# The last ten steps of an attention and expert kernel: tiles and units in other places, low halves on other engines, low terms of a product last

### What is the reference?

```python
def reference(x, W_pack, W_o, conv_k, conv_v, router_w, w1, w2, w3):
    xn = layernorm(x)
    # attention: 16 query heads, 8 key/value heads, head size 128, window of 128 keys
    q, k, v = split(xn @ W_pack)
    q, k = rope(q), rope(k)
    k, v = causal_conv2(k, conv_k), causal_conv2(v, conv_v)
    probs = softmax(where(mask, q @ k.T / sqrt(128), lowest))
    attention = (probs @ v).reshape(...) @ W_o
    # experts: all 8 are computed, the gates keep the 4 best of each token
    gates = normalised_top4(softmax(xn @ router_w))
    h1 = silu(einsum('th,ehi->eti', xn, w1))
    h2 = silu(einsum('eti,eij->etj', h1, w2))
    out_e = einsum('etj,ejh->eth', h2, w3)
    return x + attention + einsum('eth,te->th', out_e, gates)
```

### What was edited?

`TAIL` places four pieces anew: output tiles 2, 5 and 6, and the hidden unit of chunk 0, which moves to the head of its step. In `attend`, `project_out` and the first tile of an output group, the products with the low half of the factor made last come last, behind a wait of their own; the products ahead of them wait for the high half alone. For the last two units DVE makes the low half of the probabilities (`low_probs`) in place of GpSimd. In the last steps, DVE makes the low half of an odd hidden unit at the head of the next step, GpSimd that of an even one after the next step's `low_probs`, and DVE adds the last tile of a step after `unfold`.

```diff
--- before.py
+++ after.py
@@ -278,16 +278,17 @@
 
         LAST = EXPERTS - 1
         TAIL = {55: [None, None, ("y", LAST, 0), ("y", LAST, 1)],
-                56: [None, None, ("y", LAST, 2), None],
+                56: [None, None, None, ("y", LAST, 2)],
                 57: [None, None, ("y", LAST, 3), None],
-                58: [None, None, ("h", 2, LAST, 1, 0), None],
+                58: [("h", 2, LAST, 1, 0), None, None, None],
                 59: [None, None, ("h", 2, LAST, 1, 1), None],
                 60: [None, None, ("h", 2, LAST, 1, 2), None],
                 61: [None, None, ("h", 2, LAST, 1, 3), None],
-                62: [None, None, ("y", LAST, 4), None],
-                63: [None, None, ("y", LAST, 5), ("y", LAST, 6)],
+                62: [None, None, ("y", LAST, 4), ("y", LAST, 5)],
+                63: [None, None, ("y", LAST, 6), None],
                 64: [None, None, ("y", LAST, 7), None]}
         FIRST_TAIL = min(TAIL)
+        LAST_PROBS = UNITS - 2
 
         def mixture(g, i):
 
@@ -550,12 +551,14 @@
 
                 if is_number(u) and u == 0:
                     pe.wait_ge(lt_done, HALVES)
-                wait(pe, ptlo_done, u + 1)
+                wait(pe, pthi_done, u + 1)
                 wait(pe, vlo_done, 2 * g + i * P // HALF + 1)
                 wait(pe, olo_done, u)
-                terms = [(a, b, kt) for kt in ((0, 1) if i else (1,))
-                         for a, b in ((v_hi, pt_hi), (v_hi, pt_lo), (v_lo, pt_hi))]
+                tiles = (0, 1) if i else (1,)
+                terms = [(a, pt_hi, kt) for kt in tiles for a in (v_hi, v_lo)] + [(v_hi, pt_lo, kt) for kt in tiles]
                 for n, (a, b, kt) in enumerate(terms):
+                    if n == 2 * len(tiles):
+                        wait(pe, ptlo_done, u + 1)
                     last = nc.tensor.matmul(o_ps[:, 0:GROUP * P], a[:, i - 1 + kt, :],
                                             b[:, kt * GROUP * P:(kt + 1) * GROUP * P],
                                             start=n == 0, stop=n == len(terms) - 1)
@@ -564,11 +567,13 @@
             def project_out(g, i, u):
 
                 wait(pe, wolo_done, g + 1)
-                wait(pe, olo_done, u + 1)
+                wait(pe, ohi_done, u + 1)
                 wait(pe, acc_done, u)
-                terms = [(a, b, h) for h in range(GROUP)
-                         for a, b in ((ot_hi, wo_hi), (ot_hi, wo_lo), (ot_lo, wo_hi))]
+                terms = [(ot_hi, b, h) for h in range(GROUP) for b in (wo_hi, wo_lo)]
+                terms += [(ot_lo, wo_hi, h) for h in range(GROUP)]
                 for n, (a, b, h) in enumerate(terms):
+                    if n == 2 * GROUP:
+                        wait(pe, olo_done, u + 1)
                     last = nc.tensor.matmul(wo_ps[:, 0:HIDDEN], a[:, i % 2, h * P:(h + 1) * P], b[:, h, :],
                                             start=n == 0, stop=n == len(terms) - 1)
                 last.then_inc(wo_mm, 1)
@@ -620,9 +625,15 @@
                     last_chunk = is_number(e) and e == EXPERTS - 1 and tile >= TILES // 2
                     wait(pe, silu_done, first + (2 if last_chunk else 3) * IC - 2 + t)
                 toks = slice(t * P, (t + 1) * P)
-                terms = [(a, b, k) for k in range(IC) for a, b in ((h2_hi, w3_hi), (h2_hi, w3_lo), (h2_lo, w3_hi))]
+                if t == 0:
+                    terms = [(h2_hi, b, k) for k in range(IC) for b in (w3_hi, w3_lo)]
+                    terms += [(h2_lo, w3_hi, k) for k in range(IC)]
+                else:
+                    terms = [(a, b, k) for k in range(IC) for a, b in ((h2_hi, w3_hi), (h2_hi, w3_lo), (h2_lo, w3_hi))]
                 for n, (a, b, k) in enumerate(terms):
-                    if t == 0 and n % 3 == 0:
+                    if t == 0 and n < 2 * IC and n % 2 == 0:
+                        wait(pe, hhi_done, 2 * quarter_no + IC + k + 1)
+                    if t == 0 and n >= 2 * IC:
                         wait(pe, hlo_done[k % 2], quarter_no + IC // 2 + k // 2 + 1)
                     last = nc.tensor.matmul(y_banks[t][:, 0:HIDDEN], a[:, k, toks], b[:, k, :],
                                             start=n == 0, stop=n == len(terms) - 1)
@@ -1095,6 +1106,11 @@
                                         key_sides[:, tiles, :].unsqueeze(2).to_broadcast(shape),
                                         ALU.mult).then_inc(unfolded, 1)
 
+            def low_probs(i, u):
+                wait(dve, pthi_done, u + 1)
+                nc.vector.tensor_tensor(pt_lo[:, :], pt[:, :], pt_hi[:, :].bitcast(F32),
+                                        ALU.subtract).then_inc(ptlo_done, 1)
+
             def silu(unit):
 
                 _, layer, e, half, c = unit
@@ -1134,16 +1150,23 @@
                 rotated = part_exists(pg) and PARTS[p][0] != V_SLOT
                 if rotated:
                     by_cos(pg, p)
+                if alone(*step_before(g, i)):
+                    for unit in deferred(g, i):
+                        low_unit(unit)
                 _, i1, u1 = unit_at(g, i, -2)
                 if unit_exists(u1):
                     high_out(i1, u1)
                 _, i3, u3 = unit_at(g, i, -3)
                 if unit_exists(u3):
                     add_out(g, i, i3, u3)
+                ga, ia, ua = unit_at(g, i, -1)
+                if unit_exists(ua) and ua >= LAST_PROBS:
+                    low_probs(ia, ua)
                 if unit_exists(u1):
                     low_out(i1, u1)
-                for unit in deferred(g, i):
-                    low_unit(unit)
+                if not alone(*step_before(g, i)):
+                    for unit in deferred(g, i):
+                        low_unit(unit)
                 piece(0)
                 g2, i2, u2 = unit_at(g, i, 2)
                 if unit_exists(u2):
@@ -1175,9 +1198,12 @@
                     gate()
                 for unit in hidden_units(g, i)[:-1]:
                     low_unit(unit)
-                piece(3)
+                if not alone(g, i):
+                    piece(3)
                 if unit_exists(u0):
                     unfold(g0, i0, u0)
+                if alone(g, i):
+                    piece(3)
 
             steps(dve, step)
 
@@ -1258,18 +1284,21 @@
                 if part_exists(pg) and PARTS[p][0] != V_SLOT:
                     by_sin(pg, p)
                 g0, i0, u0 = unit_at(g, i, -1)
-                if unit_exists(u0):
+                if unit_exists(u0) and u0 < LAST_PROBS:
                     low_probs(g0, i0, u0)
+                if alone(*step_before(g, i)):
+                    for unit in hidden_units(*step_before(g, i)):
+                        if unit[4] % 2 == 0:
+                            low_unit(unit)
                 for hg, hp in split_parts(g, i):
                     low_part(hg, hp)
                 for refill in refills(g, i):
                     low_weights(*refill)
                 even = [unit for unit in hidden_units(g, i) if unit[4] % 2 == 0]
                 if alone(g, i):
-                    even = [None] + even
+                    even = []
                 for unit in even[:1]:
-                    if unit:
-                        low_unit(unit)
+                    low_unit(unit)
                 _, i2, u2 = unit_at(g, i, 2)
                 if unit_exists(u2):
                     normalise(i2, u2)
```

### What does the profiler show before the change?

How to read it: one execution, slowest core, us unless ns; L and a number is a source line. 1 busy time by engine, 2 the same in 40 slices (tenths; PEclk the granted TensorE clock), 3 DMA queues, 4 the chain that set the end, 5 groups by cost and what they waited for, 6 DMA issues and landing times.

```text
span 645.0 us, 11220 instructions
## 1 busy us (share of the span) xinstructions
PE 623.3 (97%) x3704; PEld 548.6 (85%) x3704; DVE 480.6 (75%) x906; ACT 419.5 (65%) x956; POOL 477.2 (74%) x396
## 2 busy tenths in 40 slices
PE   6889999999999999999999999999999999999786
PEld 6567888898988989898898989889898988988776
DVE  6658677875887778786778758877787867887774
ACT  4656676766767666767767667676667677675640
POOL 2495869867897878868698678978778786976641
PEclk8899999999999999999999999999999999999999
DMA  8311011102011021100121020110211000000000
GB/s 268 131 67 34 34 49 67 34 1 67 17 66 34 2 77 37 69 2 34 50 66 33 1 67 17 67 33 2 74 37 71 1 2 18 1 1 1 9 26 33
DMA packets 23192, 27.31 MB, mean 42 GB/s; under 512 B 1888, under 2 KB 16736, under 8 KB 23136
## 3 DMA queue, kind: packets, MB, share of 16 engines
q1 hardware_dynamic: 23136, 26.60, 12.2%
HBM read 25.55 MB, written 1.05 MB: 41 GB/s over the span
## 4 chain that ended last, share of the span: by engine, by line
PE 82%; DVE 7%; issue 4%; ACT 4%; POOL 1%; DMA 1%; SPq 1%; POOLq 0%; DVEq 0%; ACTq 0%
PE h_ps L599 13%; PE h_ps L601 12%; PE h_ps L600 12%; PE part_ps L509 12%; PE wo_ps L572 6%; PE y_ps L627 6%; PE o_ps L559 6%; PE h_ps L627 6%; PE s_ps L524 2%; PE s_ps L523 2%; PE s_ps L522 2%; PE pt_ps L546 2%; DMA w_raw<-in_L_ffn_w 1%; PE pt_ps L533 1%; POOL w_lo L1206 1%
## 5 line engine op out<-in xcount | busy, mean ns | idle before, releaser
L1102 DVE SCALAR_TENSOR_TENSOR unit_sb<-unit_sb,h_ps 128x512 f32<-128x512 f32 x128 | 87.5, 684 | 95.2 <-ACT unit_sb L815 95.1
L1253 POOL TENSOR_TENSOR h_lo<-unit_sb,h_hi 128x512 fp32r<-128x512 f32 x64 | 87.1, 1361 | 46.1 <-ACT h_hi L822 46.1
L822 ACT CAST h_hi<-unit_sb 128x512 fp32r<-128x512 f32 x128 | 79.7, 623 | 61.1 <-DVE unit_sb L1102 59.6
L1245 POOL TENSOR_TENSOR pt_lo<-pt,pt_hi 128x512 fp32r<-128x512 f32 (+1 forms) x64 | 81.9, 1280 | 30.3 <-ACT pt_hi L794 30.3
L599 PE MATMUL h_ps<-h_hi,w_hi 128*128 128x512 f32 x256 | 101.3, 396 | 2.6 <-POOL w_lo L1206 2.6
L786 ACT ACTIVATE st<-st,low 128x128 f32<-128x128 f32 x128 | 50.4, 396 | 77.9 <-DVE low L1033 77.9
L601 PE MATMUL h_ps<-h_hi,w_lo 128*128 128x512 f32 x256 | 100.2, 391 | 0.0
L600 PE MATMUL h_ps<-h_lo,w_hi 128*128 128x512 f32 x256 | 100.2, 391 | 0.0
L815 ACT ACTIVATE unit_sb<-h_ps 128x512 f32<-128x512 f32 x128 | 76.1, 595 | 31.6 <-PE h_ps L601 30.2
L1206 POOL TENSOR_TENSOR w_lo<-w_raw,w_hi 128x512 fp32r<-128x512 f32 x64 | 95.7, 1510 | 1.3 <-ACT w_hi L705 0.8
L1221 POOL TENSOR_TENSOR rot_sin<-swapped,sin_sb 128x512 f32<-128x512 f32 x48 | 62.8, 1308 | 36.1 <-ACT swapped L752 36.1
(11 more groups left out here) (146 smaller groups left out, 1898.1 us busy)
## 6 DMA issues: line engine op xcount, KB each, us to landing
w_raw<-in_L_ffn_w SPq DMA_DIRECT2D x16, 512.0 KB, 3.3
w_raw<-in_L_ffn_w SPq DMA_DIRECT2D x8, 1024.0 KB, 5.0
wa_raw<-in_L_attn_W_pack SPq DMA_DIRECT2D x16, 128.0 KB, 2.5
wa_raw<-in_L_attn_W_pack SPq DMA_DIRECT2D x8, 256.0 KB, 2.7
wo_raw<-in_L_attn_W_o SPq DMA_DIRECT2D x8, 256.0 KB, 2.6
acc<-in_L_attn_hidden SPq DMA_DIRECT2D x4, 256.0 KB, 4.5
out<-acc SPq DMA_DIRECT2D x8, 128.0 KB, 1.7
cos_sb<-in_cos SPq DMA_DIRECT2D x1, 512.0 KB, 6.0
```

What stands on the lines that cost most here:

```text
L822: nc.scalar.copy(halves_of(layer)[0][:, c, :], unit_sb[:, c % 2, :]).then_inc(hhi_done, 1)
L1102: nc.vector.scalar_tensor_tensor(unit_sb[:, c % 2, :], unit_sb[:, c % 2, :], 1.0, h_ps[c % 2][:, :], ALU.add, ALU.mult).then_inc(silu_done, 1)
L1245: nc.gpsimd.tensor_tensor(pt_lo[:, cols], pt[:, cols], pt_hi[:, cols].bitcast(F32), ALU.subtract).then_inc(ptlo_done, 1)
L1253: nc.gpsimd.tensor_tensor(lo[:, c, :], unit_sb[:, c % 2, :], hi[:, c, :].bitcast(F32), ALU.subtract).then_inc(hlo_done[0], 1)
```

### How fast was the old version?

| | |
|---|---|
| time, median of 3 runs | 647.12 us (645.65 to 648.17) |
| the profiled execution's own time | 647.13 us |
| its span in the profile | 645.0 us |
| TensorE (PE) busy | 623.3 us, 97% |
| DVE busy | 480.6 us, 75% |
| ACT busy | 419.5 us, 65% |
| GpSimd (POOL) busy | 477.2 us, 74% |
| TensorE in the stretch 500 to 580 us | 80.0 us of 80 |
| TensorE in the stretch 580 to 645 us | 53.8 us of 65 |

### What was expected?

TensorE sets the pace until 584 us, then waits on the softmax chain of DVE, ACT and GpSimd; 8.2 us of waits less 3.2 remaining gives 5.0, so 647.1 becomes 642.1 us, between 639.9 and 645.0.

### Did it help?

The edit hardly moved the run time (-0.35%).

| | before | after |
|---|---|---|
| time, median of 20 runs each | 646.49 us (644.63 to 648.17) | 644.23 us (642.68 to 645.27) |
| the profiled execution's own time | 647.13 us | 644.62 us |
| its span | 645.0 us | 642.5 us |
| first product of the last expert's output tile 0 to the end of DVE's last add | 57.91 us | 55.80 us |

The ratio is 0.9965, with an interval of 0.9955 to 0.9976: 0.35% faster, 2.3 us, where 5.0 were forecast. In the profiled executions 2.1 us of the 2.5 lie between the two events of the last line, in the stretch that `TAIL` and the new order on DVE and GpSimd act on. Ahead of it the execution after was 0.8 us shorter, 0.7 of it in a wait for a first transfer (1.7 us in place of 2.4), and behind it 0.4 longer.

A forecast was written before the change was run, and what follows sets the result against it.

The forecast's parts named there:

- The forecast that 2.1 us go: Step 58: TensorE's 2.1 us wait for the unfold before the value transposes goes, the hidden unit's 2.8 us running ahead.
- The forecast of 1.6 us for the new wait: Step 56: with output tile 2 moved, the projection still starts at rot, its wait growing from 0.2 to about 1.8 us.
- The forecast that nearly all of the 3.5 us for `pt_lo` go: Last ten steps: high terms cover about 0.5 us of each wait, output tiles follow late transposes, DVE replaces GpSimd for two units.
- The forecast that 1.0 of the 1.5 us for `h_lo` stays: Last hidden unit: about 1.0 of 1.5 us stays, its high half coming late once TensorE arrives earlier.
- The forecast that 0.4 of the 0.9 us at the end stays: Wait for the last ot_lo: about 0.4 of 0.9 us stays, since only the two low products then follow it.
- The two sums: Waits from 584 us on: 8.2 us that can be won, of which 1.0 + 0.4 + 1.8, or 3.2, remains.
- The way for a slower end: Step 58's scores come 2.8 us later, passed on in full, 1.6 lost, no wait shrinking: 651.5 us; slower had chance 0.04.

### Why the direction was right and the size was not

**The outcome.** The change made the kernel 0.35% faster, 2.3 us, where 5.0 us were forecast. 644.23 us lies in the range of 639.9 to 645.0, but "faster by over 0.5%" had a chance of 0.78 and "within 0.5%" only 0.18. That the range was met is in part luck: the median of the kernel before is 646.49 us over 20 runs, 0.6 below the 647.12 that the forecast started from, and 0.35% off 647.12 would be 644.9, at the range's edge. The main cause of the gain: in the last 20 us TensorE waits 1.77 us in place of 4.63, as low halves that it waited for (of the probabilities and of the last hidden unit) are ready or are used last. The main cause of the shortfall: up to step 58 as much waiting came back (3.58 us) as was taken away (3.64), since the forecast had nothing for a wait for the low half of the values (1.51 us), and behind another wait the granted clock fell, which took 1.0 us in the profiled execution.

**How the gain divides.** These are the single waits of TensorE from 622 us on, before (five lines) and after (three); in brackets stands the wait and what ended it. `pt_lo` is the low half of the transposed probabilities, `h_lo` that of a hidden unit, `ot_lo` that of the attended values, `acc` the running sum of the output.

```profile
623.86 0.39 PE L559 MATMUL o_ps<-pt_hi,v_hi 128*128 128x256 f32 x1 [0.52 <-POOL pt_lo L1245]
628.39 0.39 PE L627 MATMUL y_ps<-w_hi,h_hi 128*128 128x256 f32 x1 [1.54 <-DVE h_lo L1111]
632.75 0.39 PE L559 MATMUL o_ps<-pt_hi,v_hi 128*128 128x256 f32 x1 [0.66 <-POOL pt_lo L1245]
638.55 0.39 PE L559 MATMUL o_ps<-pt_hi,v_hi 128*128 128x256 f32 x1 [1.02 <-POOL pt_lo L1245]
641.13 0.36 PE L572 MATMUL wo_ps<-wo_hi,ot_hi 128*128 128x256 f32 x1 [0.89 <-DVE ot_lo L1003]
```

```profile
627.33 0.36 PE L562 MATMUL o_ps<-pt_hi,v_hi 128*128 128x256 f32 x1 [0.71 <-DVE ot_lo L1014]
635.97 0.36 PE L562 MATMUL o_ps<-pt_hi,v_hi 128*128 128x256 f32 x1 [0.45 <-DVE ot_lo L1014]
638.24 0.36 PE L577 MATMUL wo_ps<-wo_hi,ot_hi 128*128 128x256 f32 x1 [0.61 <-DVE acc L1022]
```

The table adds such waits up for the kernel before and the changed kernel, and for the latter with parts put back, all in us. The way is the time from the first product of output tile 0 to the end of the last add.

| kernel | waits, tile 0 to 622 us | waits from 622 us | the way | way less waits |
|---|---|---|---|---|
| before | 3.64 | 4.63 | 57.91 | 49.64 |
| changed, clock falls | 3.58 | 1.77 | 55.80 | 50.45 |
| steps 62 to 64 put back | 3.91 | 2.60 | 55.86 | 49.35 |
| terms in their old order | 3.62 | 1.95 | 55.26 | 49.69 |
| tile 2 put back | 3.27 | 1.75 | 54.82 | 49.80 |
| hidden unit put back, clock falls | 2.86 | 1.75 | 55.09 | 50.48 |
| tile 2 and hidden unit put back, clock falls | 3.40 | 1.75 | 56.08 | 50.93 |

Without a fall of the clock, what is left after the waits is 49.35 to 49.80 us whatever the placing; with one it is 50.45 to 50.93. So nearly all of the gain is waits taken away behind 622 us. Neither half of the change is the whole of it: with steps 62 to 64 put back alone the gain was 0.23% (interval 0.09 to 0.36) in place of 0.35%, and with the old order of the terms alone 0.46% (0.28 to 0.64). Each of the two by itself takes away most of the 2.20 us for `pt_lo`: 0.40 are left with steps 62 to 64 put back, 0.61 with the old order of the terms. At full clock the way of the changed kernel would be 54.79 us, put together from two profiles, a gain of 3.1; the profiled execution gained 2.1. What the new order of the hidden units' low halves in steps 59 to 61 is worth by itself was not tested.

**The forecast that 2.1 us go, with the hidden unit ahead of the value transposes.** The unfold is DVE's reading of the transposed probabilities out of their PSUM bank, which the value transposes of step 58 write next. This step failed. The wait for the unfold went, but one of 1.51 us for `v_lo`, the low half of the values, came. The transposed probabilities use the same PSUM bank as the value transposes, and must wait until ACT and DVE have read the values from it. Before, the hidden unit's 2.8 us of matmuls lay over this way; at the head of the step it does not. The wait stood in the code (`vlo_done` in `transpose_probs`), and the forecast looked only at what the value transposes wait for, not at who waits for them. With the hidden unit alone put back the way got 0.71 us shorter, in a profile with the same fall of the clock, and the median was 643.03 us. The 0.71 and the 1.0 us of the fall are not two prices to add: with the unit put back and a fall, unit 61's unfold comes at 40.18 us after tile 0, and with the unit moved and no fall at 39.87, against 40.88 with the move and the fall.

**The forecast of 1.6 us for the new wait ahead of the projection in step 56.** Its size was near: 2.07 us in all, where 1.8 were forecast, for `rot`, DVE's rotated queries or keys. Its price was not. At full clock the kernel with this wait (2.08 us) and the one with tile 2 put back (0.64 us) reach the unfold of unit 61 at 39.87 and 39.90 us: the longer wait of TensorE here cost nothing by itself. What did cost was the granted clock, which the forecast left out: in the changed kernel's profile it fell to 0.50 behind the wait, the projection's matmuls started 0.43 us apart in place of 0.23, and 1.01 us was lost up to unit 61. The page "TensorE: Matmul & The Clock Gate" of the Trainium skill, section "What's actually happening", gives the gate two states, 1.2 and 2.4 GHz, set by how busy TensorE has been; the trace agrees, with 0.50 and 1.00 as its two levels.

**The forecast that nearly all of the 3.5 us for `pt_lo` go.** They went, all of them, and the 2.20 us of them behind 622 us belong to the gain. But of the 1.16 us for `pt_lo` in step 57 and the 2.10 for the unfold in step 58, which both went, only 0.43 us shows at the unfold of unit 57 (18.65 us after tile 0 against 19.08, at full clock), about what unit 55 had gained already, and 0.1 at unit 59 (29.60 against 29.70). In four kernels with the change or most of it, whose clock had not fallen by then, TensorE waited between 0.64 and 2.08 us for `rot`, and unit 57's unfold starts at 18.65 to 18.69 all the same. The reading that fits, not shown by a run of its own, is that the waits of steps 57 and 58 hung on one chain of work on DVE and ACT, whose pace the change left as it was. The step that failed is adding these waits up as if each could be won by itself.

**The forecast that 1.0 of the 1.5 us for `h_lo` stays.** It went entirely: DVE now starts this half 0.64 us ahead of GpSimd's own subtraction, and takes 0.69 us where it took 1.64. With the old order in the last steps put back it took 1.64 again, and the wait was 1.59. In its place the next product of probabilities and values waits 0.71 us for `ot_lo`, which DVE now makes after `h_lo`; near the end 0.45 us more of the same kind, behind the low half of the probabilities. These 1.2 us were not forecast.

**The forecast that 0.4 of the 0.9 us at the end stays.** The 0.9 were a wait for `ot_lo` ahead of the last projection; 0.61 us stayed, but for the add that frees the bank of that projection. The size came near, for another reason than the one given.

**The two sums.** 8.2 us of waits were to become 3.2. They became 5.4 (2.07, 1.51, 0.71, 0.45 and 0.61), and the fall of the clock took about 1 us more. Up to 622 us 1.8 were to be left, and 3.58 were; from there 1.4, and 1.77 were. So it is the first part that failed, and the forecast of the second was nearly right. The way for a slower end, a delay of the scores passed on in full, did not come: unit 59 is at 29.60 against 29.70 at full clock.

**What stays open.** The clock fell behind a wait of 2.07 us in the changed kernel's profile, and not behind 2.08 us in the profile with steps 62 to 64 put back, nor behind the old kernel's 2.10 us. With the gap filled by twelve matmuls it fell later, behind 1.82 us for `v_lo`. Each profile is one execution. Over its 20 runs the changed kernel had a mean granted clock below 0.993 in 10 (median 644.87 us) and of 0.993 or more in the other 10 (643.37 us); the kernel before, in 33 other runs, below it in 10 (648.01 us) and at or above it in 23 (646.41 us). This mean is over the whole execution and doesn't say where the clock fell: one profile with a fall in the last steps has 0.997, one without has 0.993. So whether the change makes a fall there more frequent, these counts don't settle. Which DVE or ACT operation sets the pace from unit 56 to 59 was not taken apart further.

### What carries over to other kernels?

Before a piece of work is moved to fill a wait, list what it covered in its old place: who uses the same PSUM bank next, and by which engines' reads that bank comes free. Waits of one engine that all hang on one chain of other engines are not won one by one, if the chain keeps its pace; compare the times of one recurring operation in both traces to see whether the chain itself moved. And where TensorE is idle near the end, count what a fall of its clock takes, about 1 us here, beside the wait.

### What did the runs show of the hardware?

The same subtraction on DVE (128 x 512, both inputs in SBUF) takes 0.69 us when it starts ahead of GpSimd's, and 1.64 us when GpSimd's 1.27 us subtraction began 0.18 us before it: it then ended 0.55 us after GpSimd was done, in the kernel before as in the one with steps 62 to 64 put back. Before the change both low halves of odd hidden units in the last steps took 1.64 and 1.66 us, after it 0.69 us each; the time from unit 59's unfold to unit 60's fell from 6.11 to 5.30 us. The page "SBUF — State Buffer" of the Trainium skill, section "SBUF: two separate sides", says that the pair of ports which DVE and GpSimd share is held by whichever starts first for its whole instruction, with the other blocked; the times in these traces agree where GpSimd starts first, and no row shown here has GpSimd held up behind DVE.

A wait of TensorE of about 2 us sometimes brought the granted clock down to 0.50 (behind 2.07 and 2.09 us) and sometimes did not (behind 2.08 us), in kernels that are the same up to that place. The projection's matmuls behind it then started 0.43 us apart in place of 0.23.
